# Graph layer and routed feed-forward: order of the first one-hot tiles, the second raw batch and its normalization

## The diff under test

Ahead of VectorE's main loop the tiles of groups 2 and 3 are built before the moments of the second raw batch instead of after its factors, those of groups 4 and 5 between moments and factors, those of groups 6 and 7 after the factors; ten small instructions that set constants of the routing move into the loop's first turn. On ScalarE the root and the four scalings of the second raw batch (groups 4 to 7) move from ahead of the main loop into its turns 0, 1 and 2, each behind that turn's copy of a sum.

```diff
@@ ScalarE
-            for k in range(2):
-                raw_deviate(k)
-                for g in range(RAW_BATCH * k, RAW_BATCH * (k + 1)):
-                    raw_norm(g)
+            raw_deviate(0)
+            for g in range(RAW_BATCH):
+                raw_norm(g)
...
             for g in range(TICKS):
                 if g < NG:
                     stage_group(g)
+                if g == 0:
+                    raw_deviate(1)
+                if g in (1, 2):
+                    raw_norm(2 * g + 2)
+                    raw_norm(2 * g + 3)
                 if g == 4:
                     raw_deviate(2)
@@ VectorE
+            build(1)
             raw_moments_of(1)
+            build(2)
             raw_factors_of(1)
-            routing_constants()
-            for q in range(1, (AHEAD + 1) // 2):
-                build(q)
+            build(3)
             for g in range(TICKS):
                 n = g - LAG
...
+                if g == 0:
+                    routing_constants()
                 if g == 3:
                     raw_moments_of(2)
```

## What the kernel has to compute

```python
def _layernorm(x, axis=-1, eps=1e-05):
    m = jnp.mean(x, axis=axis, keepdims=True)
    v = jnp.var(x, axis=axis, keepdims=True)
    return (x - m) / jnp.sqrt(v + eps)

# graph layer: 6250 nodes of 256 features, 206250 edges sorted by dst, 8 relations
hx = jnp.einsum('ni,rio->rno', x, weight)
agg = jax.ops.segment_sum(hx[edge_type, src], dst, num_segments=num_nodes)
node_repr = agg * ALPHA ** 0.5 + h_bias + (x @ loop_weight) * (1.0 - ALPHA) ** 0.5

# feed-forward on the best half of the rows but one, by a learned weight
weights = (jnp.einsum('bsd,do->bso', x, wr) + br)[..., 0]
h = jax.nn.gelu(jnp.einsum('bkd,dh->bkh', sel, w1) + b1)
y = (jnp.einsum('bkh,hd->bkd', h, w2) + b2) * w_sel[..., None]
return processed + x          # y scattered back into rows of zeros

# the whole
x = x + graph_layer(_layernorm(x))
x = x + feed_forward(_layernorm(x)[None])[0]
```

## Where the time went without the edit

| | |
|---|---|
| median of 3 runs | 2109.4 us (2108.82 to 2110.3) |
| the profiled execution | 2108.64 us |
| its span | 2107.0 us |
| busy: TensorE, VectorE, ScalarE, GpSimd | 82%, 38%, 35%, 72% |
| gathers from the table on GpSimd, number and mean | 1550, 951 ns |
| first and last start of these gathers | 75.6 and 2020.1 us |
| issue gap ahead of a gather | 0.30 us |
| granted TensorE clock, share of full | 0.944 |

### Profiler output for the unedited kernel

How to read it: one execution, slowest core, us unless ns; L and a number is a source line. 1 busy time by engine, 2 the same in 40 slices (tenths; PEclk the granted TensorE clock), 3 DMA queues, 4 the chain that set the end, 5 groups by cost and what they waited for, 6 DMA issues and landing times.

```text
span 2107.0 us, 30549 instructions
## 1 busy us (share of the span) xinstructions
PE 1726.9 (82%) x8696; PEld 1470.1 (70%) x8696; DVE 795.6 (38%) x1880; ACT 735.4 (35%) x1524; POOL 1524.5 (72%) x1615
## 2 busy tenths in 40 slices
PE   2697987888888888888888888888888898888882
PEld 1486776776776777677677767767777677777772
DVE  8643343233334333333433333343333334334336
ACT  6633333332333233233323323333332333333342
POOL 7677777777777777777777777777777777777720
PEclk9899999999999999999999999999999999999995
DMA  9943433433433433433343443333433433343336
GB/s 326 327 146 106 126 106 107 126 107 106 127 107 106 126 107 107 127 106 107 117 117 108 117 117 107 116 116 107 117 116 107 117 116 105 111 121 105 108 101 199
DMA packets 126310, 265.88 MB, mean 126 GB/s; under 512 B 32206, under 2 KB 72957, under 8 KB 126138
## 3 DMA queue, kind: packets, MB, share of 16 engines
q0 software_dynamic: 76704, 209.56, 34.1%
q1 hardware_dynamic: 37002, 42.02, 6.0%
q10 hardware_dynamic: 12432, 12.32, 1.8%
HBM read 244.53 MB, written 19.25 MB: 125 GB/s over the span
## 4 chain that ended last, share of the span: by engine, by line
POOL 52%; issue 18%; PE 14%; SPq 6%; DMA 5%; DVE 2%; ACT 2%; ACTq 0%; DVEq 0%; POOLq 0%
POOL messages L487 52%; PE bank L792 5%; SPq L428 4%; PE bank L824 3%; DMA messages<-normed_table,gather_rows 3%; PE bank L855 2%; PE bank L845 2%; DMA closed<-in_x 1%; SPq L418 1%; DVE acc L1295 1%; DMA normed_table<-closed 1%; ACT hidden L656 1%; PE bank L802 1%; SPq L425 0%; PE bank L826 0%
## 5 line engine op out<-in xcount | busy, mean ns | idle before, releaser
L487 POOL DMA_INDIRECT messages<-normed_table,gather_rows x1550 | 1473.6, 951 | 478.0 <-issue 461.8
L792 PE MATMUL bank<-messages,onehot 128*128 128x256 f32 x3196 | 835.3, 398 | 299.1 <-DMA messages<-normed_table,gather_rows 243.3
L792 PEld LDWEIGHTS bank<-messages,onehot 128*128 128x128 f32 x3196 | 580.0, 195 | 407.2 <-DMA messages<-normed_table,gather_rows 284.7
L1132 DVE SCALAR_TENSOR_TENSOR sums<-bank,regular,sums 128x256 f32 x538 | 260.2, 484 | 1217.7 <-PE bank L802 1151.9
L608 ACT ACTIVATE stage<-bank 128x256 f32<-128x256 f32 x538 | 207.3, 386 | 1291.9 <-PE bank L792 1253.8
L824 PE MATMUL bank<-rel_sb,closed 128*128 128x256 f32 x1568 | 356.1, 380 | 0.2
L824 PEld LDWEIGHTS bank<-rel_sb,closed 128*128 128x128 f32 x1568 | 298.5, 191 | 42.3 <-ACT closed L616 1.1
L1050 DVE TENSOR_TENSOR onehot<-bank,keys 128x768 f32<-128x768 f32 x269 | 254.8, 948 | 0.1
L845 PEld LDWEIGHTS bank<-normed_t,w_sb 128*128 128x128 f32 x1568 | 217.4, 222 | 4.4
L802 PE MATMUL bank<-ident,stage 128*128 128x128 f32 x1076 | 208.7, 276 | 11.7 <-ACT stage L608 11.3
L845 PE MATMUL bank<-normed_t,w_sb 128*128 128x128 f32 x1568 | 215.8, 304 | 0.0
(11 more groups left out here) (163 smaller groups left out, 587.8 us busy)
## 6 DMA issues: line engine op xcount, KB each, us to landing
side<-normed_table SPq DMA_DIRECT2D x2048, 1.0 KB
messages<-normed_table,gather_rows POOLq DMA_INDIRECT x1550
acc<-in_x SPq DMA_DIRECT2D x12, 512.0 KB, 9.6
residual<-resid ACTq DMA_DIRECT2D x12, 512.0 KB
node_out<-acc SPq DMA_DIRECT2D x12, 512.0 KB
normed_x<-normed_table ACTq DMA_DIRECT2D x11, 512.0 KB
messages<-residual SPq DMA_DIRECT2D x6, 896.0 KB, 10.9
rel_sb<-in_L_gnn_weight SPq DMA_DIRECT2D x2, 1024.0 KB, 7.2
```

What stands on the lines that cost most here:

```text
L487: pool.indirect_dma_start(messages[0:EP, g % RING, j * D:(j + 1) * D], None, x if g < RAW else table, bass.IndirectOffsetOnAxis(ap=gather_ ...
L792: last = nc.tensor.matmul(banks[g % STAGES][:, 0:D], onehot[0:EP, g % SLOTS, j, :], rows, start=(j == 0), stop=(j == J - 1))
L1132: V.scalar_tensor_tensor(sums[:, :, to], banks[TURNS[g % 2]][:, 0:D].rearrange("p (n m) -> p n m", m=W), regular[:, 0:1], sums[:, :, to], ...
```

## Forecast, written ahead of the run

GpSimd's gathers were taken to bound the kernel from 75.6 to 2020 us. Removing 6.10 - 0.30 = 5.8 us of idling ahead of the first table gather gives 2109.4 - 5.8 = 2103.6 us, range 2102.0 to 2106.5.

## Measured

Run time stayed within half a per cent, down by 0.25%.

Over eight runs of each kernel the changed one takes 2103.52 us (2101.04 to 2104.33) and the one before 2109.07 us (2105.01 to 2110.41). The ratio is 0.9975, 95% interval 0.9966 to 0.9984: 0.25% faster, between 0.16% and 0.34%.

A forecast was written before the change was run, and what follows sets the result against it.

The forecast's parts named there:

- GpSimd's stream of indirect gathers: On GpSimd from 75.6 to 2020 us: bounds the kernel, never truly stalls after its first table gather, 0.30 us between gathers.
- the 5.8 us: GpSimd's idling ahead of the first table gather: 6.10 - 0.30 = 5.8 us vanish and no new stall replaces them.
- ScalarE's copy: ScalarE's copy of the first sum, at 71.64 us behind 6.00 us of scaling, can come near 63.5 us.
- the one-hot tiles: VectorE's tiles of groups 2 and 3, built only at 67.33 us before; those of group 2 exist near 61 us after.
- Group 2: Its sum, which the first table gather needs, is done near 66 us, ahead of 69.8, where GpSimd is ready.
- Group 3: Its sum waits for VectorE's first addition, near 69 us, and is due only at 73.5 us.
- Group 4: Its sum comes near 73 us and is due at 77.3 us.
- Group 5: Its sum comes near 76 us and is due at 81 us.
- SyncE's side tile: It holds TensorE for 12.82 us until 213.35 us and stays there; TensorE then waits some 18 us and catches up.
- the backlog: Route to 2111 us: the larger backlog behind the side tile stalls the ring once, taking back 5.8 us and about one more.
- the scaling spread between the copies: Other route to 2111 us: ScalarE's spread scaling stalls the ring once, taking back 5.8 us and about one more.

## Review

### Why the prediction was right, and where one step of it was not

**What bounds.** The prediction took GpSimd's stream of indirect gathers as what bounds the kernel from the first gather out of the table to the end, since its only real wait after that point was the 6.1 us ahead of the first one. This held nearly to the last gather: the last wait of TensorE for gathered rows ends at 1999.52 us in the changed kernel, 16 us ahead of the last gather, and behind the last gather where the first was held back (2027.60 us). Holding the first gather back by 9.95 us in the changed kernel, with the copies and tiles left early, raised the time by 8.0 us, from 2103.52 to 2111.53. Over all six kernels the start of that gather in the profiled execution orders the medians, but for 0.4 us:

| kernel | first table gather, us | median, us |
|---|---|---|
| the whole change | 70.04 | 2103.52 |
| the whole change, first side tile loaded earlier | 70.39 | 2103.12 |
| ScalarE's part alone | 71.89 | 2105.27 |
| before | 75.57 | 2108.31 and 2109.07 |
| VectorE's part alone | 76.81 | 2110.01 |
| the whole change, gather held back | 79.99 | 2111.53 |

The Trainium skill, in GPSIMD Engine Reference, section 4 (When to use GPSIMD), says that a pair of GpSimd's cores generates the descriptors of each DMA it issues. The trace fits that: a gather occupies GpSimd for 0.951 us and 0.30 us of issue behind it, and the next one starts without waiting for the rows to land: with the first gather held back, the last gather started at 2023.5 us and TensorE waited for its rows until 2027.60.

**The main cause.** The first table gather starts at 70.04 instead of 75.57 us, because the sum that it needs, group 2's, is done 3.4 us before the gather is due. ScalarE copies the first sum at 63.55 instead of 71.64 us, ahead of the scaling instead of behind it, and VectorE's tiles for group 2 are there at 60.9 us. GpSimd's idle time ahead of the gather fell from 6.10 to 0.30 us, the 5.8 us that the prediction took off 2109.4 us to reach 2103.6. The gather moved by 5.53 us, since the profiled execution ran 0.27 us later up to there (its last table store starts at 56.90 against 56.63 us); counted from that store it moved by 5.80. The median fell by 5.5 us, and by 4.8 us against the 28 later runs of the kernel before (2108.31 us). That it met 2103.6 within 0.1 us is in part luck, as those two sets of runs differ by 0.8 us.

**Which part brings it.** The prediction named both ScalarE's copy, which stood behind 6.00 us of scaling, and the one-hot tiles. The whole gain needs both. VectorE's reordering alone gave 2110.01 us against 2108.31, no gain (ratio 0.9996 to 1.0014); ScalarE's alone gave 2105.27 us, 3.0 us less (0.9975 to 0.9993). With ScalarE's part alone group 2's sum waits for its tiles until 68.69 us and its six matmuls take 2.93 us, so GpSimd idles 1.39 us and the first table gather starts at 71.89, 1.85 us after that of the whole change; 0.71 us of this is a later prologue of that execution.

**No new wait.** Group 2 was forecast to be summed near 66 us and is, at 65.05 plus 1.61. Group 3 was to wait for VectorE's first addition near 69 us, with 73.5 due; the addition comes at 70.33 and the gather that needs group 3's sum runs on time at 73.79. The ten constants of the routing stand directly ahead of that addition on VectorE, from 67.82 to 69.49 us; there was room for them. Group 4 was forecast near 73 us and is summed by 73.9. Group 5's last matmuls start at 77.77 us instead of near 76, behind a wait of 1.88 us for VectorE's addition, still ahead of 81.3, where they are due.

**The step that missed.** The prediction held that SyncE's side tile, the one tile of group 47 that SyncE loads row by row and for which TensorE waits until 213.35 us before the change, stays where it is, and that TensorE then waits some 18 us. It did not stay: TensorE resumed at 217.40 us, the first row load having started at 111.1 instead of 107.2 us. TensorE came 5.2 us earlier and the tile 4.05 us later, so the wait grew from 12.82 to 22.03 us instead of 18. The size was wrong, the judgement of it right: GpSimd was by then about eight groups ahead, by an estimate from its pace of one tile in 1.25 us ((217.40 - 70.04) / 1.25 = 118 tiles, 39 groups past 16, against 47) where the ring allows fourteen, and its gathers from the table never waited longer than the ordinary gap of 0.3 us. With the side tile loaded early, TensorE's waits for side tiles fell from 28.6 to 3.9 us and the kernel took 2103.12 us, the same. So neither of the routes by which the prediction saw 2111 us, the backlog or the scaling spread between the copies stalling the ring, occurred.

**What stays open.** The last table gather starts 4.6 us earlier in the profiled executions (2015.5 against 2020.1), not 5.53. The 1550 gathers were 0.9 us longer in sum (1474.5 against 1473.6 us), which accounts for it. The six profiled executions agree on this: from the first table gather to the last they need between 1943.0 and 1948.1 us, and when the gathers' own busy time is taken off (1472.1 to 1477.0 us), 470.9 to 471.1 us of gaps are left in each. So no kernel put a wait into the stream, and what differs is how long a gather takes. Whether the change has a part in that, one profile of each kernel does not tell.

### What to carry to other kernels

When one engine issues a long stream with a constant gap, look for the one wait at its start that is longer than the gap: most of it is passed on to the end (8.0 of 9.95 us in the run that held the first gather back), even when it is 0.3% of the time and 2000 us from the end. When it is gone, look for the next one of its kind: here a wait of 1.32 us six gathers earlier, for the very first sum, now sets the start of the stream; what it is worth was not tried. When an engine's in-order program puts a batch of preparation ahead of the first small copy that others wait for, interleave them, and check every operand of the waiting instruction: here freeing only one of two gave 0 or 3.0 us, where both gave 4.8 against the same runs. A long wait of another engine, 22 us here, may be worth nothing; ask whether the stream that bounds ever stalls on it.

### What the runs showed of the hardware

- SyncE issued its plain DMAs later in the changed kernel. Its first side row load started at 107.2 and 107.4 us where the first table gather started at 75.57 (before) and 76.81 (VectorE's part alone), and at 111.1 us in both profiles where it started at 70.04 (the whole change) and 71.89 (ScalarE's part alone). With that gather at 79.99 it was 109.25 us. The order is not strict, and single DMAs weigh in: the load of the loop weights took 3.94 us to issue in the last of these and 3.64 us with ScalarE's part alone, against 1.27 us before and 1.70 in the changed kernel. The Trainium skill, in DMA: Bandwidth & Descriptors, Queues, rings and completion order, says that each DMA engine takes turns between the queues it has work for. That fits, and the DMA share from 68 to 130 us is 0.88 before and 0.92 after; no run here isolates it.
- The pace of the gathers differs between profiled executions. With ScalarE's part alone the profiled execution took 2107.42 us against a median of 2105.27, and its 1550 gathers were busy for 1477.0 us (mean 953 ns); with VectorE's part alone it took 2108.35 us against a median of 2110.01, and they were busy for 1472.1 us (950 ns). The 4.9 us between the two sums are about as much as the change brought, so a single execution would not have shown it.
- The chain of waits charges SyncE more than it costs. In the changed kernel it reads

```profile
POOL 45%; PE 17%; issue 17%; SPq 11%; DMA 6%; DVE 3%; ACT 2%; DVEq 0%; ACTq 0%; POOLq 0%
```

  with 11% on SyncE's queue, against 6% before. Followed back, it runs through GpSimd's and TensorE's work to 324.59 us, where TensorE had waited for the second side tile, and from there along SyncE's issues to 68.86 us:

```profile
324.59 1.89 PE L796 MATMUL bank<-messages,onehot 128*128 128x256 f32 x4 [5.08 <-DMA side<-normed_table]
```

  Before the change it turned to SyncE at the first side tile, at 213.35 us. In the changed kernel GpSimd's stream had no gap over 0.31 us from 70 to 330 us. With the first side tile loaded early the chain still charged 10% to SyncE's queue, although the wait of 22 us was gone and nothing had been gained by that, so the waits of the bounding engine, with their longest, say more than the shares of this chain.
